# Hybrid attention layer on one core: a power and one Newton step for the token norms, group weights on VectorE, and an earlier copy of the heads

## The chip, the cores and the metric

The kernel runs on 1 core of one Trainium2 chip. The metric is device time in microseconds (us) of one execution; the lower the better. The engines are named as in the profile: PE (TensorE), DVE (VectorE), ACT (ScalarE), POOL (GpSimd) and SP (the queue that issues the DMAs). Each engine works through its own list of instructions in order and waits on semaphores.

## The reference, cut to what matters

```python
# layer 0: x is (4, 128, 64, 64); N = 4096 positions per image
h = group_norm(x, norm_w, norm_b)
q, k, v = h @ Wq + bq, h @ Wk + bk, h @ Wv + bv
attn = softmax(q @ k.T * C ** -0.5)              # over all 4096 positions
x = x + (attn @ v) @ Wo + bo
# layer 1, on tokens t of 128 channels
_ln_t(v) = (v - mean(v)) / sqrt(var(v) + 1e-5)   # over the 128 channels of a token
n = _ln_t(t); q, k, v = n @ Wq.T + bq, ...
t = t + (q @ k_window.T) / sqrt(128) @ v_window   # linear attention, blocks of 256 with windows
n = _ln_t(t); p = softmax(n @ router_w + router_b); top 2 of 8 experts, renormalised
t = t + sum over the two of p_i * (n @ expert_w[i] + expert_b[i])
```

Two token norms per tile therefore need 1/sqrt(var + 1e-5), each for 512 tokens, held as 128 partitions x 4.

## The kernel before, in words

The work is cut into 32 tiles of 512 positions (`NALL`), 8 to an image. A tile is 16 slots: in a slot PE computes scores of 128 queries against 1024 keys, so four slots (`NG`) make one row group of queries. Every engine runs its own loop `for slot in range(END)`, and tables such as `SCORE_AT`, `HEADS_AT`, `TOTAL_AT` and `SIDE_AT` say which jobs stand in which slot. The order in which the loop body names the jobs is the order on that engine; nothing but semaphores ties the engines.

What happens to one slot of scores: PE fills one of two PSUM banks (L978, six matmuls); DVE takes the negated maximum (`take_max`, L724); ACT exponentiates (`exponentiate`, L463), which gives the bank back to PE two slots on; five slots later (`DELAY`) ACT scales the result into the high fp16 part (`split_high`, L474), DVE makes the low part (`split_low`, L734), and SP issues a DMA that turns both. PE multiplies them with the values (`values`, L996 to L998) into the accumulator `psO`.

The scale of `split_high` is the group weight. In the slot in which a group ends, DVE joins the four maxima (L728), ACT makes the rescaling (`part_scales`, L454), and POOL sums the row sums (`join_sums`, L330 to L334). One slot later DVE inverts the total (`invert_total`, L740) and POOL multiplies the inverse into the rescaling (`part_weights`, L339). ACT waits for that with its next `split_high` of a new group.

After the 16 slots of values of a tile, ACT copies `psO` out (`copy_heads`, L481, to `osb`). PE's first values matmul of the next tile, one slot later, waits for `heads_copied`. In ACT's loop `copy_heads` stands behind the slot's `part_scales`, `exponentiate` and the key, value and query copies.

The side work of a finished tile (`side(n, j)`, j = 0 to 15 by slot) follows in the slots of later tiles: adding the residual (POOL L324), the first token norm (k = 0, one tile later: sums in ACT at j = 1, squares L501 at j = 2, 1/sqrt at j = 3, the scaling `ln_scale` L509 at j = 5, PE's `turn_norm` L1012 at j = 6), keys, queries and windows, the second token norm (k = 1, three tiles later: squares at j = 3, 1/sqrt at j = 5, needed by the gate logits L796 at j = 10), and four tiles later the eight experts: PE spreads a gate (L1079), DVE multiplies (`gate_input`, L832), PE multiplies with the expert's weights (L1083).

The 1/sqrt of a token norm is split. DVE's `ln_seed` (L747) scales and shifts the sums and makes a bit seed (`rsqrt_seed`, L295, L297, L298); POOL's `ln_rsqrt` runs three Newton steps of four operations each (`rsqrt_newton`, L304 to L310), every one of which waits for the one before, and for k = 0 the offset (L351). The group norm of layer 0 uses the same two helpers, on DVE alone, and is not touched.

Of the kernel before, what the change touches and what calls it, by code (L numbers as in the profile page):

```python
# [5 lines left out]
def conv_attn_hybrid_kernel(nc, x, norm_w, norm_b, wq, bq, wk, bk, wv, bv_rows, wo, bo,  # L6
# [4 lines left out]
    ALU = mybir.AluOpType  # L11
# [3 lines left out]
    B, C, N = x.shape  # L15
# [24 lines left out]
    TOP = 32768.0  # L40
    PTOP = 16384.0
    RSQRT_SEED = float(0x5F3759DF)
    RSQRT_STEPS = 16
    SETUP_STEPS, WEIGHT_STEPS = 26, 21
    PREP_STEPS = NCH + 23
    GATE_STEPS = 8
# [4 lines left out]
    with ctx:  # L51
        def sb(name, shape, dt=fp32):
            return ctx.enter_context(nc.sbuf_tensor(name, shape, dt))
# [10 lines left out]
        sel = sb("sel", [P, E, P], bf16)  # L64
        lower = sb("lower", [P, E * E])
        halves = sb("halves", [P, 4])
        edges = sb("edges", [P, 2, 4])
        wq_s, wk_s, wvo_s = (sb(n, [P, P]) for n in ("wq_s", "wk_s", "wvo_s"))
        wq1_s = sb("wq1_s", [P, P])
# [244 lines left out]
        @block.gpsimd  # L314
        def _(pool):
            nc.gpsimd.memset(ones, 1.0).then_inc(consts_made, 1)
            nc.gpsimd.memset(halves[:, :], 1.5).then_inc(consts_made, 1)
            nc.gpsimd.memset(sel[:, :, :], 0.0).then_inc(consts_made, 1)
            nc.gpsimd.memset(eb_s[:, :], 0.0).then_inc(consts_made, 1)

            def residual(m):
                pool.wait_ge(heads_copied, m + 1)
                pool.wait_ge(residual_loaded, 16 * (m + 1))
                nc.gpsimd.tensor_tensor(tt[:, m % 2, :], osb, tt[:, m % 2, :], ALU.add).then_inc(layer0_out, 1)  # L324

            def join_sums(t):
                p = t % 2
                pool.wait_ge(parts_scaled, t + 1)
                pool.wait_ge(probs_made, NG * t + NG)
                nc.gpsimd.tensor_tensor(prod[:, p, :], rowsum[:, p, :], rescale[:, p, :], ALU.mult).then_inc(total_made, 1)  # L330
                pool.wait_ge(total_made, 3 * t + 1)
                nc.gpsimd.tensor_tensor(prod[:, p, 0:2], prod[:, p, 0:2], prod[:, p, 2:4], ALU.add).then_inc(total_made, 1)
                pool.wait_ge(total_made, 3 * t + 2)
                nc.gpsimd.tensor_tensor(total[:, p:p + 1], prod[:, p, 0:1], prod[:, p, 1:2], ALU.add).then_inc(total_made, 1)  # L334

            def part_weights(t):
                p = t % 2
                pool.wait_ge(inverse_made, t + 1)
                nc.gpsimd.tensor_scalar(weight[:, p, :], rescale[:, p, :], inverse[:, p:p + 1], PTOP, ALU.mult,  # L339
                                        ALU.mult).then_inc(weights_made, 1)  # L340

            def ln_mean(k, m):
                pool.wait_ge(summed[k], m + 1)
                nc.gpsimd.tensor_scalar(nmean[k][:, :], tsum[k][:, :], -1.0 / C, None, ALU.mult).then_inc(mean_made[k], 1)

            def ln_rsqrt(k, m):
                s = [rsm[k][:, i, :] for i in range(4)]
                assert rsqrt_newton(nc.gpsimd, s, rsqrt_step[k], RSQRT_STEPS * m, 4, halves[:, :]) == RSQRT_STEPS
                if k == 0:
                    pool.wait_ge(rsqrt_step[0], RSQRT_STEPS * (m + 1))  # L350
                    nc.gpsimd.tensor_tensor(noff[:, :], nmean[0][:, :], s[3], ALU.mult).then_inc(offset_made, 1)  # L351

            def mask_edges(m):
                pool.wait_ge(l1_kv_stored, 2 * m + 2)
                for s in (0, 1):
                    last = nc.gpsimd.tensor_tensor(v3[:, :, 2 * s, :], v3[:, :, 1, :],
                                                   edges[:, s, :].unsqueeze(2).to_broadcast([P, 4, P]), ALU.mult)
                last.then_inc(edges_masked, 1)

            def break_ties(m):  # L360
                pool.wait_ge(compared, m + 1)
                nc.gpsimd.tensor_tensor(equal[:, :, :], equal[:, :, :],
                                        lower[:, :].unsqueeze(1).to_broadcast([P, 4, E * E]), ALU.mult).then_inc(tie_step, 1)
                pool.wait_ge(tie_step, m + 1)
                nc.gpsimd.tensor_tensor(above[:, :, :], above[:, :, :], equal[:, :, :], ALU.add).then_inc(tied, 1)

            def gate_parts(m):
                pool.wait_ge(weighed, m + 1)
                if m:
                    pool.wait_ge(gates_turned, m)  # L370
                part = [gparts[:, :, :].rearrange("p a (r n) -> p a r n", n=GROW)[:, :, :, q * E:(q + 1) * E]
                        for q in range(GPARTS)]
                nc.gpsimd.tensor_tensor(gt4[:, :, GPARTS, :], gt4[:, :, 0, :],
                                        rsm[1][:, 3, :].unsqueeze(2).to_broadcast([P, 4, E]), ALU.mult).then_inc(part_step, 1)
                pool.wait_ge(part_step, 4 * m + 1)
                nc.gpsimd.tensor_copy(part[0], gt4[:, :, :, :]).then_inc(part_step, 1)
                pool.wait_ge(part_step, 4 * m + 2)
                nc.gpsimd.tensor_tensor(gr[:, :, :, :], gt4[:, :, :, :], part[0], ALU.subtract).then_inc(part_step, 1)
                pool.wait_ge(part_step, 4 * m + 3)
                nc.gpsimd.tensor_copy(part[1], gr[:, :, :, :]).then_inc(part_step, 1)  # L380
                pool.wait_ge(part_step, 4 * m + 4)
                nc.gpsimd.tensor_tensor(part[2], gr[:, :, :, :], part[1], ALU.subtract).then_inc(parted, 1)

            def side(n, j):
                if has(n, 1):
                    if j == 0:
                        residual(n - 1)
                    if j == 1:
                        ln_mean(0, n - 1)
                    if j == 3:  # L390
                        ln_rsqrt(0, n - 1)
                    if j == 9:
                        mask_edges(n - 1)
                if has(n, 3):
                    if j == 0:
                        ln_mean(1, n - 3)
                    if j == 5:
                        ln_rsqrt(1, n - 3)
                    if j == 11:
                        break_ties(n - 3)  # L400
                    if j == 13:
                        gate_parts(n - 3)

            pool.wait_ge(consts_loaded, CONSTS)
            pool.wait_ge(consts_made, 4)
            for slot in range(END):
                if slot - 1 in TOTAL_AT:
                    part_weights(TOTAL_AT[slot - 1])
                if slot in TOTAL_AT:
                    join_sums(TOTAL_AT[slot])  # L410
                if slot in SIDE_AT:
                    side(*SIDE_AT[slot])

        @block.scalar
        def _(act):
# [156 lines left out]
            for slot in range(END):  # L572
                if slot - DELAY in SCORE_AT:
                    split_high(*SCORE_AT[slot - DELAY])
                if slot in SCORE_AT:
                    n, i = SCORE_AT[slot]
                    if i % NG == NG - 1:
                        part_scales(n, i)
                    exponentiate(n, i)
# [5 lines left out]
                    query_high(QUERY_AT[slot])  # L585
                if slot in CENTRE_AT:
                    store_centred(CENTRE_AT[slot])
                if slot in HEADS_AT:
                    copy_heads(HEADS_AT[slot])
                if slot in NORM_AT:  # L590
                    normalise(*NORM_AT[slot])
                if slot in SIDE_AT:
# [3 lines left out]
        def _(dve):  # L596
# [140 lines left out]
            def invert_total(t):  # L737
                dve.wait_ge(total_made, 3 * t + 3)
                p = t % 2
                v.reciprocal(inverse[:, p:p + 1], total[:, p:p + 1]).then_inc(inverse_made, 1)  # L740

            def ln_seed(k, m):
                dve.wait_ge(squared[k], m + 1)
                if k == 1 and m:
                    dve.wait_ge(parted, m)
                s = [rsm[k][:, i, :] for i in range(4)]
                v.tensor_scalar(s[0], tsq[k][:, :], 1.0 / C, LN_EPS, ALU.mult, ALU.add).then_inc(rsqrt_step[k], 1)  # L747
                dve.wait_ge(rsqrt_step[k], RSQRT_STEPS * m + 1)
                rsqrt_seed(v, s, rsqrt_step[k], RSQRT_STEPS * m, 1)

            def l1_keys_values(m, i):
                dve.wait_ge(l1_kv_made, 2 * m + i + 1)
# [87 lines left out]
            def side(n, j):  # L840
# [3 lines left out]
                    if j == 9:  # L844
                        result(n - 4)
                if has(n, 1):
                    if j == 3:
                        ln_seed(0, n - 1)
                    if j in (7, 8):
                        l1_keys_values(n - 1, j - 7)  # L850
                    if j in (10, 11):
                        add_windows(n - 1, j - 10)
                if has(n, 3):
                    if j == 5:
                        ln_seed(1, n - 3)
                    if j == 10:
                        gate_logits(n - 3)
                    if j == 11:
# [333 lines left out]
```

## Time and profile before

| | |
|---|---|
| median of 3 runs | 2152.53 us (2152.06 to 2152.56) |
| the profiled execution's own time | 2152.65 us |
| its span, from the first to the last instruction | 2150.7 us |
| PE busy | 2015.6 us (94%) |
| DVE busy | 1804.1 us (84%) |
| ACT busy | 1599.2 us (74%) |
| POOL busy | 586.7 us (27%) |
| mean granted TensorE clock | 0.988 of full speed |

The busy shares are averages over the span. Its first 40 us are set-up, up to about 300 us the side work of the first tiles is joined step by step, and from about 2040 us on there are no more scores and only side work is left.

### The profile page before, as it was taken

The page shows a single profiled execution, that of the slowest core. Times are in us where ns is not written, and L with a number is a line of the kernel's source. Part 1 is how long each engine was busy: PE and PEld are TensorE (multiplying, and loading weights), DVE is VectorE, ACT ScalarE, POOL GpSimd, SP SyncE. Part 2 cuts the span into 40 slices and gives each one's busy share as a digit, 9 for nine tenths or more (in the row PEclk, how much of TensorE's full clock was granted, in tenths as well). Part 3 has the DMA queues.
Part 4 walks back from the last instruction along what each step waited for, and adds up shares of the span by engine and source line. Part 5 has one row for each costly group of instructions (what it writes and reads, how often), then busy time and mean ns, then how long its engine had stood idle before and what let it go on. Part 6 is the DMA issues. An engine that isn't in the chain of part 4 may idle for free.

```text
span 2150.7 us, 34945 instructions
## 1 busy us (share of the span) xinstructions
PE 2015.6 (94%) x11815; PEld 1283.7 (60%) x11903; DVE 1804.1 (84%) x3204; ACT 1599.2 (74%) x3122; POOL 586.7 (27%) x1704
## 2 busy tenths in 40 slices
PE   4888999999999999999999999999999999999976
PEld 1555566665666666665666666666566666666642
DVE  4887898898898888898888888989888888888834
ACT  3887787778777778878677887777777877788620
POOL 0011132332223332332222322232222233323332
PEclk9999999999999999999999999999999999999987
DMA  2798887776788777886677888886668887778800
GB/s 68 143 173 159 153 157 155 145 138 123 138 156 150 146 147 152 150 154 133 123 138 150 157 152 154 152 150 135 123 128 152 152 147 142 147 148 146 156 23 15
DMA packets 1083173, 297.47 MB, mean 138 GB/s; under 512 B 1068156, under 2 KB 1070684, under 8 KB 1082996
## 3 DMA queue, kind: packets, MB, share of 16 engines
q1 hardware_dynamic: 1081268, 294.78, 73.1%
q8 instruction: 95, 1.56, 0.3%
q14 instruction: 82, 0.67, 0.1%
q10 hardware_dynamic: 1728, 0.46, 0.1%
HBM read 18.35 MB, written 8.39 MB: 12 GB/s over the span
## 4 chain that ended last, share of the span: by engine, by line
PE 47%; DVE 21%; ACT 17%; issue 10%; POOL 5%; DMA 1%; ACTq 0%; DVEq 0%; POOLq 0%
PE psS L978 14%; DVE probs L724 9%; PE ps L1083 7%; ACT probs L463 7%; PE psO L996 5%; PE psO L997 5%; PE psO L998 5%; ACT split L474 4%; DVE split L734 4%; PE ps L1034 3%; PE ps L1024 2%; PE ps L1079 2%; ACT y L501 2%; POOL rsm L308 1%; DVE zg L832 1%
## 5 line engine op out<-in xcount | busy, mean ns | idle before, releaser
L463 ACT ACTIVATE probs<-psS,nb,sc 128x1024 f32<-128x1024 f32 x512 | 614.0, 1199 | 251.0 <-DVE probs L724 250.5
L734 DVE SCALAR_TENSOR_TENSOR split<-probs,weight,split 128x1024 f16<-128x1024 f32 x512 | 675.2, 1319 | 92.2 <-ACT split L474 86.3
L724 DVE TENSOR_SCALAR_CACHE_REDUCE probs<-psS,nsc 128x1024 bf16<-128x1024 f32 x512 | 655.1, 1280 | 101.3 <-PE psS L978 94.2
L474 ACT ACTIVATE split<-probs,weight 128x1024 f16<-128x1024 f32 x512 | 586.1, 1145 | 88.5 <-POOL weight L339 87.4
L996 PE MATMUL psO<-turned_p,vh 128*128 128x256 f16 x2048 | 559.5, 273 | 23.7 <-ACT zg L481 23.7
L997 PE MATMUL psO<-turned_p,vh 128*128 128x256 f16 x2048 | 559.2, 273 | 0.0
L998 PE MATMUL psO<-turned_p,vl 128*128 128x256 f16 x2048 | 559.0, 273 | 0.0
L978 PE MATMUL psS<-kh,qh 128*128 128x512 f16 x1024 | 305.7, 380 | 10.9 <-ACT probs L463 7.4
L978 PE MATMUL psS<-kh,ql 128*128 128x512 f16 x1024 | 305.5, 380 | 0.0
L978 PE MATMUL psS<-kl,qh 128*128 128x512 f16 x1024 | 305.5, 380 | 0.0
L1083 PE MATMUL ps<-zg,ew_s 128*128 128x512 f32 x512 | 268.1, 606 | 11.7 <-DVE zg L832 9.3
L996 PEld LDWEIGHTS psO<-turned_p,vh 128*128 128x128 f16 x2048 | 201.1, 98 | 116.2 <-ACT zg L481 37.4
L330 POOL TENSOR_TENSOR prod<-rowsum,rescale 128x4 f32<-128x4 f32 x128 | 31.2, 244 | 872.5 <-ACT probs L463 872.5
L997 PEld LDWEIGHTS psO<-turned_p,vh 128*128 128x128 f16 x2048 | 200.8, 98 | 83.2 <-issue 16.2
L998 PEld LDWEIGHTS psO<-turned_p,vl 128*128 128x128 f16 x2048 | 200.7, 98 | 23.5
L832 DVE TENSOR_TENSOR zg<-ps,t 128x512 f32<-128x512 f32 x256 | 174.4, 681 | 36.8 <-PE ps L1079 35.3
L978 PEld LDWEIGHTS psS<-kh,qh 128*128 128x128 f16 x1024 | 98.2, 98 | 144.7 <-issue 92.8
L978 PEld LDWEIGHTS psS<-kh,ql 128*128 128x128 f16 x1024 | 100.4, 98 | 121.5 <-issue 1.1
L978 PEld LDWEIGHTS psS<-kl,qh 128*128 128x128 f16 x1024 | 100.4, 98 | 121.5 <-issue 1.1
L304 POOL TENSOR_TENSOR rsm<-rsm 128x4 f32<-128x4 f32 x192 | 62.5, 325 | 169.0 <-DVE rsm L298 159.0
L1083 PEld LDWEIGHTS ps<-zg,ew_s 128*128 128x128 f32 x512 | 97.8, 196 | 14.6 <-issue 3.6
L463 ACT ACTIVATION_READ_ACCUMULATOR probs<-psS,nb,sc 128x1 f32 x512 | 98.4, 192 | 0.0
(175 smaller groups left out, 2333.0 us busy)
## 6 DMA issues: line engine op xcount, KB each, us to landing
h<-x_in SPq DMA_DIRECT2D x32, 256.0 KB, 3.8
turned_p<-split SPq DMA_TRANSPOSE x512, 4.3
tt<-x_in SPq DMA_DIRECT2D x32, 256.0 KB, 3.8
out<-ob SPq DMA_DIRECT2D x32, 256.0 KB, 3.0
ew_s<-expert_w SPq DMA_DIRECT2D x1, 512.0 KB
wkv_s<-l_wkvT SPq DMA_DIRECT2D x1, 128.0 KB
bkv_s<-l_bkv_rows SPq DMA_DIRECT2D x1, 128.0 KB
turned_p<-c_sel SPq DMA_DIRECT2D x1, 96.0 KB
```

The lines of the kernel that those rows point to most:

```text
L304: eng.tensor_tensor(s[1], s[3], s[3], ALU.mult).then_inc(step, 1)
L463: nc.scalar.activation(probs[:, k % RP, :], bank("scores", k), ACT.Exp, scale=sc[:, :], bias=nb[:, t % 2, g:g + 1], accum_out=rowsum[:, t ...
L474: nc.scalar.activation(split[:, k % RH, 0, :], probs[:, k % RP, :], ACT.Copy, scale=weight[:, t % 2, g:g + 1]).then_inc(high_split, 1)
L724: v.tensor_scalar(probs[:, k % RP, 0:KG // 2].bitcast(bf16), bank("scores", k), nsc[:, :], None, ALU.mult, ALU.min, accum_out=nb[:, t % 2, ...
L734: v.scalar_tensor_tensor(split[:, k % RH, 1, :], probs[:, k % RP, :], weight[:, t % 2, g:g + 1], split[:, k % RH, 0, :], ALU.mult, ALU.sub ...
L832: v.tensor_tensor(zg[:, e % 2, :], ps2[:, :], t1[:, m % 2, :], ALU.mult).then_inc(gated, 1)
L978: last = mm(dst[:, half * T:(half + 1) * T], q[:, n % 2, query], key[:, at:at + T], start=first, stop=final)
L996: mm(dst, vh[:, kt, :], high, start=(kt == 0), stop=False)
L997: mm(dst, vh[:, kt, :], low, start=False, stop=False)
L998: last = mm(dst, vl[:, kt, :], high, start=False, stop=(kt == KT - 1))
L1034: last = mm(ps0[:, 0:3 * P], k3[:, 2 * i + u, :], v3[:, 2 * i + u, :, :].rearrange("p a n -> p (a n)"), start=(u == 0), stop=(u == 1))
L1083: mm(ps1[:, :], ew_s[:, e, :], zg[:, e % 2, :], start=False, stop=(e == E - 1)).then_inc(expert_done, 1)
```

## The change

Four edits:

1. **1/sqrt of the token norms.** DVE's `ln_seed` goes. POOL waits for the squares itself, scales and shifts them, raises them to the power -0.5 (a `tensor_tensor` with `ALU.pow` against a tile of -0.5), and does one Newton step: 7 operations on POOL in place of 4 on DVE and 12 on POOL.
2. **Group weights.** `part_weights` moves from POOL to DVE, right behind the reciprocal in `invert_total`, with a wait on the reciprocal.
3. **Heads.** In ACT's loop `copy_heads` moves from behind `exponentiate` and the copies to the place right behind `split_high`, ahead of `part_scales` and `exponentiate` of the same slot.
4. One more small tile, `exponent`, set by a `memset` at the start.

```diff
-    RSQRT_STEPS = 16
+    RSQRT_STEPS = 7
...
+            nc.gpsimd.memset(exponent[:, :], -0.5)
...
-            def part_weights(t):
-                p = t % 2
-                pool.wait_ge(inverse_made, t + 1)
-                nc.gpsimd.tensor_scalar(weight[:, p, :], rescale[:, p, :], inverse[:, p:p + 1], PTOP, ALU.mult,
-                                        ALU.mult).then_inc(weights_made, 1)
...
             def ln_rsqrt(k, m):
+                pool.wait_ge(squared[k], m + 1)
+                if k == 1 and m:
+                    pool.wait_ge(parted, m)
+                step, base = rsqrt_step[k], RSQRT_STEPS * m
+                var, square, half, scale = (rsm[k][:, i, :] for i in range(4))
+                nc.gpsimd.tensor_scalar(var, tsq[k][:, :], 1.0 / C, LN_EPS, ALU.mult, ALU.add).then_inc(step, 1)
+                pool.wait_ge(step, base + 1)
+                nc.gpsimd.tensor_tensor(scale, var, exponent[:, :], ALU.pow).then_inc(step, 1)
+                nc.gpsimd.tensor_scalar(half, var, -0.5, None, ALU.mult).then_inc(step, 1)
+                pool.wait_ge(step, base + 3)
+                nc.gpsimd.tensor_tensor(square, scale, scale, ALU.mult).then_inc(step, 1)
+                pool.wait_ge(step, base + 4)
+                nc.gpsimd.tensor_tensor(square, square, half, ALU.mult).then_inc(step, 1)
+                pool.wait_ge(step, base + 5)
+                nc.gpsimd.tensor_tensor(square, square, halves[:, :], ALU.add).then_inc(step, 1)
+                pool.wait_ge(step, base + 6)
+                nc.gpsimd.tensor_tensor(scale, scale, square, ALU.mult).then_inc(step, 1)
...
-                if slot - 1 in TOTAL_AT:
-                    part_weights(TOTAL_AT[slot - 1])
...
             for slot in range(END):
                 if slot - DELAY in SCORE_AT:
                     split_high(*SCORE_AT[slot - DELAY])
+                if slot in HEADS_AT:
+                    copy_heads(HEADS_AT[slot])
...
-                if slot in HEADS_AT:
-                    copy_heads(HEADS_AT[slot])
...
                 v.reciprocal(inverse[:, p:p + 1], total[:, p:p + 1]).then_inc(inverse_made, 1)
-
-            def ln_seed(k, m):
-                dve.wait_ge(squared[k], m + 1)
-                if k == 1 and m:
-                    dve.wait_ge(parted, m)
-                s = [rsm[k][:, i, :] for i in range(4)]
-                v.tensor_scalar(s[0], tsq[k][:, :], 1.0 / C, LN_EPS, ALU.mult, ALU.add).then_inc(rsqrt_step[k], 1)
-                dve.wait_ge(rsqrt_step[k], RSQRT_STEPS * m + 1)
-                rsqrt_seed(v, s, rsqrt_step[k], RSQRT_STEPS * m, 1)
+                dve.wait_ge(inverse_made, t + 1)
+                v.tensor_scalar(weight[:, p, :], rescale[:, p, :], inverse[:, p:p + 1], PTOP, ALU.mult,
+                                ALU.mult).then_inc(weights_made, 1)
...
-                    if j == 3:
-                        ln_seed(0, n - 1)
...
-                    if j == 5:
-                        ln_seed(1, n - 3)
```

## Rows read from the trace of the kernel before

**Rows 1.** The page: span; busy time, share and instructions of PE.

```profile
span 2150.7 us, 34945 instructions
PE 2015.6 (94%) x11815; PEld 1283.7 (60%) x11903; DVE 1804.1 (84%) x3204; ACT 1599.2 (74%) x3122; POOL 586.7 (27%) x1704
```

**Rows 2.** Busy time by stretch (us, instructions), then granted clock, DMA share, GB/s.

```profile
40.00:300.00 260.00, 230.52 (x1401) 144.36 (x1399) 214.10 (x326) 202.38 (x340) 44.73 (x143) 0.97 0.81 148
300.00:2040.00 1740.00, 1692.96 (x10093) 1091.91 (x10175) 1527.01 (x2703) 1365.05 (x2682) 512.02 (x1467) 1.00 0.78 145
```

**Rows 3.** Waits of the whole span: engine, line, releaser, us, times, longest.

```profile
PE psO L996 <- ACT zg L481: 23.7, 28, 1.6
...
PE ps L1012 <- ACT y L509: 12.8, 4, 3.8
...
PE ps L1083 <- DVE zg L832: 9.3, 17, 0.6
...
ACT split L474 <- POOL weight L339: 87.4, 88, 3.3
```

**Rows 4.** Timeline at the end of a tile: start, us, instruction, idle before, releaser.

```profile
1318.58 1.14 ACT L474 ACTIVATE split<-probs,weight 128x1024 f16<-128x1024 f32 x1
...
1319.82 1.19 ACT L463 ACTIVATE probs<-psS,nb,sc 128x1024 f32<-128x1024 f32 x1
...
1320.50 0.59 PE L978 MATMUL psS<-kh,ql 128*128 128x512 f16 x2
...
1321.00 0.76 ACT L481 ACTIVATE zg<-psO,cols,vsc 128x512 f32<-128x512 f32 x1
...
1321.82 0.28 PE L996 MATMUL psO<-turned_p,vh 128*128 128x256 f16 x1 [0.73 <-ACT zg L481]
```

**Rows 5.** Timeline around the first token norm of the same tile.

```profile
1338.48 1.28 DVE L734 SCALAR_TENSOR_TENSOR split<-probs,weight,split 128x1024 f16<-128x1024 f32 x1 [0.42 <-ACT split L474]
1338.62 1.21 POOL L308 TENSOR_TENSOR rsm<-rsm,halves 128x4 f32<-128x4 f32 x1
...
1339.68 0.15 DVE L740 RECIPROCAL inverse<-total 128x1 f32<-128x1 f32 x1
...
1341.47 0.27 POOL L339 TENSOR_SCALAR weight<-rescale,inverse 128x4 f32<-128x4 f32 x1
...
1341.77 1.15 ACT L474 ACTIVATE split<-probs,weight 128x1024 f16<-128x1024 f32 x1 [2.14 <-POOL weight L339]
...
1344.01 1.64 ACT L509 ACTIVATE y<-xt,noff,rsm 128x128 f32<-128x128 f32 x4
...
1345.72 1.02 PE L1083 MATMUL ps<-zg,ew_s 128*128 128x512 f32 x2 [0.54 <-DVE zg L832]
...
1346.58 0.60 PE L1012 MATMUL ps<-ident,y 128*128 128x128 f32 x4
```

**Rows 6.** Groups by line and shape: busy us, mean ns of one, idle before.

```profile
L356 POOL TENSOR_TENSOR v<-v,edges 128x512 f32<-128x512 f32 x64 | 65.3, 1041 | 44.6 <-DVE v L756 44.6
...
L747 DVE TENSOR_SCALAR rsm<-tsq 128x4 f32<-128x4 f32 x64 | 10.2, 160 | 1.1 <-ACT y L501 1.1
...
L631 DVE TENSOR_SCALAR sc<-ipw 128x1 f32<-128x1 f32 x1 | 0.2, 214 | 0.0
```

**Rows 7.** DVE's line L734: ns min/median/max, first and last start.

```profile
L734 DVE SCALAR_TENSOR_TENSOR split<-probs,weight,split x512: 1271/1283/2091, 58.3 to 2039.3; 128x1024 f16<-128x1024 f32 x171
```

**Rows 8.** Timeline after an early tile's token norm, as the pipeline fills.

```profile
153.16 1.11 PE L1012 MATMUL ps<-ident,y 128*128 128x128 f32 x4 [3.80 <-ACT y L509]
...
154.07 1.06 PE L978 MATMUL psS<-kh,qh 128*128 128x512 f16 x2
```

**Rows 9.** Timeline of the last tile's first token norm.

```profile
2063.46 0.17 DVE L747 TENSOR_SCALAR rsm<-tsq 128x4 f32<-128x4 f32 x1 [1.08 <-ACT y L501]
...
2064.19 0.20 POOL L304 TENSOR_TENSOR rsm<-rsm 128x4 f32<-128x4 f32 x1 [2.45 <-DVE rsm L298]
...
2067.78 1.65 ACT L509 ACTIVATE y<-xt,noff,rsm 128x128 f32<-128x128 f32 x4 [2.81 <-POOL noff L351]
```

More of the change, by code:

```diff
@@ L66, in conv_attn_hybrid_kernel @@
         halves = sb("halves", [P, 4])
+        exponent = sb("exponent", [P, 4])
         edges = sb("edges", [P, 2, 4])
@@ L346, in ln_rsqrt @@
             def ln_rsqrt(k, m):
+                pool.wait_ge(squared[k], m + 1)
[15 more added lines that the diff above has]
+                nc.gpsimd.tensor_tensor(scale, scale, square, ALU.mult).then_inc(step, 1)
                 s = [rsm[k][:, i, :] for i in range(4)]
-                assert rsqrt_newton(nc.gpsimd, s, rsqrt_step[k], RSQRT_STEPS * m, 4, halves[:, :]) == RSQRT_STEPS
                 if k == 0:
```

## The prediction

> **What bounds the kernel now.** I read the page first: the span is 2150.7 us and PE is busy for 2015.6 us of it [rows 1], so all that can be won without touching PE's work is its 135 us of idle time. The second view is busy time by stretch. From 300 to 2040 us PE is busy 1693 of 1740 us and DVE 1527 [rows 2]: PE is the bound and has 47 us of idle time there, and DVE, the next, has 12% to spare. From 40 to 300 us PE idles for 29 us [rows 2]. What is left, 59 us, lies in the set-up and in the drain after 2040 us. The third view is PE's waits over the whole span [rows 3]: 23.7 us for the copy of the heads (28 times), 12.8 us for the scaled tokens of the first norm (4 times), 9.3 us for the gated input of an expert (17 times). All three end at something that this change touches, so I followed one of each in the timeline.
>
> The execution whose rows are used took 2152.65 us, 1.9 us more than its span, and 0.1 us more than the median of 2152.53; the sum is made against 2152.65.
>
> **Part 1, the heads.** At the end of a tile ACT ends a split at 1319.72, exponentiates from 1319.82, and copies the heads from 1321.00 to 1321.76; PE has started its last score matmuls at 1320.50, is through with them some 0.6 us later, and starts the values at 1321.82 after 0.73 us of idle time [rows 4]. With the copy right behind the split it runs from about 1319.7 to 1320.5, ahead of PE's arrival at 1321.1, and the wait goes. The margin is 0.6 us, so a wait twice as long as this one is also covered, since what the copy no longer stands behind is the 1.2 us exponential, its read-out and the rescaling. What is queued behind the copy is that exponential: it starts up to 0.76 us later. It hands its bank back to PE only for the slot after next, and between lie PE's values of the next slot, so I cost it at nothing; should PE be at that bank sooner, it costs up to 0.76 us in each of 28 tiles, 21 us, the loss end of this part. ACT's own total does not change. The gain end is the whole of the row: I take 23 of the 23.7 us [rows 3].
>
> **Part 2, group weights on DVE.** 128 operations leave POOL and come to DVE. There is no row of a 128x4 product with one pointer and one constant on DVE: from below it is 160 ns (two constants), from above 214 ns (two pointers on 128x1) [rows 6]. I take 0.21 us and 0.03 us for the wait on the reciprocal: 128 x 0.24 = 31 us more on DVE. Against it DVE loses the four seed operations of 64 norms, at 160 ns and more each [rows 6]: 64 x 0.7 = 45 us with their gaps. DVE ends some 14 us lighter, which by itself buys nothing while PE is the bound.
> What counts is where the weights stood. ACT waits 87.4 us for them, 88 times, up to 3.3 us at once [rows 3]. Once per tile the reciprocal is done at 1339.83, but POOL is in the middle of its Newton steps, the weights come at 1341.74, and ACT has stood for 2.14 us [rows 5]. That delay goes on to DVE's low split and its gated input, and PE stands 0.54 us for it at 1345.72 [rows 5]; this is one of the 17 waits that make 9.3 us. On DVE the weights would be there at 1340.1, 1.6 us sooner: three times the delay that reaches PE. I take all 9 us. The ends: nothing, if DVE is late there for its own load, and 9.3 us.
>
> **Part 3, the power.** On POOL 12 Newton operations plus an offset become 7 plus the offset. In the drain, where nothing disturbs them, the first Newton operation starts at 2064.19 and ACT gets the offset at 2067.78: 3.6 us for 13, or 0.28 us for each with its hand-over; DVE's seed ahead of it took from 2063.46 to 2064.19 [rows 9]. So 4.3 us from the squares to the offset become 7 x 0.28 = 2.0 us (six known operations and the offset) plus the power, P. No row shows a power. From below P is the 0.20 us of another 128x4 operation [rows 9]; from above I have only a plain POOL operation on 128 times as much data, 1.04 us [rows 6], and a software power may lie above it. I take P = 0.6 us, nearer to the 128x4 rows as the data are so few. The chain is then 2.6 us, 1.7 us shorter, and it also begins without DVE's queue. The new waits of POOL on the squares hold up only POOL's next joining of sums, four or two slots later.
> In full flow this hides: PE turns the scaled tokens at 1346.58 and has not waited for them [rows 5]. It shows in two places. While the pipeline fills, PE waits for the scaled tokens three times, 10.5 us, the fourth of the 12.8 us being in the drain [rows 3], the first of them 3.80 us at 153.16; and right after it a pair of score matmuls takes 1.06 us where it takes 0.59 in full flow [rows 8, 4]. The granted clock has fallen to its lower level, 1.2 GHz, after that wait; the mean clock of 0.97 over 260 us [rows 2] makes some 14 us at half speed, two such falls, each costing PE about 3.4 us. Ahead of each wait stands the same late group weight, so both parts shorten it, by some 2.4 us: 3 x 2.4 = 7.2 us. Whether the clock then holds is open; I take one fall of the two, 3.4 us. Together 10.6 us, between 5 and 17. In the drain the norm of the last tile stands on the path and ACT waits 2.81 us for it [rows 9]; I take 2 us, between 0 and 4.
>
> A POOL operation that starts while DVE is in its low split is held until that ends: the Newton operation at 1338.62 took 1.21 us in place of 0.20, and DVE's split ended at 1339.76 [rows 5]. By the Trainium skill, "SBUF — State Buffer", section "SBUF: two separate sides", the two share a port pair under an exclusive lock, and whichever starts first holds it for its whole instruction; the trace agrees, also the other way round, with splits of up to 2091 ns for a median of 1283 [rows 7]. By that rule fewer POOL operations help a little, which leaves the sum as it is, but a long power would stop DVE as well, and that goes into the third rival.
>
> **The sum.** 23 + 9 + 10.6 + 2 = 44.6 us. I take 3.6 us back for small waits of PE that are now covered by the larger ones, since DVE's 12% of slack is not evenly spread. That makes 41 us, and 2152.65 - 41 is about 2111.6; I forecast 2111.5 us.
>
> **The rivals.**
> *The heads do not pay.* The stall at the tile's start is only the place where PE waits for an ACT and DVE that are late at the tile's end, and PE then waits for the same lateness at its next bank. For it: DVE's share in full flow is 88% and ACT's place is set by DVE. Against it: the copy alone ends 1.3 us sooner by order, not by load [rows 4]. The other parts remain: 2152.6 - 22 = 2131 us.
> *Nothing measurable.* Each stall taken away comes back at another engine. Against it: 47 us of idle time in 1740 [rows 2] lie mostly in named waits, and those end at the moved work [rows 3]. 2152 us.
> *The power is slow.* The place is POOL's queue. The power can begin when the sums are joined, at about 1336.8, and six known operations and the offset take 2.0 us. PE turns the tokens at 1346.58 and ACT's scaling before it takes 1.64 us [rows 5], so PE first waits at P = 6.1 us, and from there each us costs PE 1 us in every one of 32 tiles. The gain of 41 us is used up at 1.3 us more, P = 7.4. At P = 9 us the time is 2111.5 + 32 x 2.9 = 2204 us. For it: a power is software on that engine and no row bounds it, and while it runs it would hold DVE's splits by the rule above. Against it: 4 values per partition, where 512 values cost 1.04 us in plain arithmetic [rows 6]; P = 7.4 would be 37 times the 0.20 us row.
> *More than summed.* Both clock falls go and every small hand-over behind the stalls too: 2111.5 - 14 = 2097 us or a little less.
>
> **How the numbers follow.** The forecast with its own spread (2100 to 2124 us) has 62%, more than summed 10%, the heads that don't pay (2124 to 2145) 17%, nothing measurable 4%, the slow power or an ACT held by the early copy so that it costs more than all else brings 7%. A measurement of this kernel can tell a change of about 0.2%, 4.3 us, from none. Faster by more than that: 90%; within it: 3%; slower: 7%. The range takes the forecast, most of more than summed and the near part of the heads case: 2094 to 2136 us.
>
> **What would show it.** Right: the wait of L996 for L481 is gone or below 5 us; ACT's wait for the weights falls from 87.4 us to below 40 and names DVE, with none over 1 us; the waits of L1083 for L832 below 3 us; the waits of L1012 before 300 us below 2 us each; PE's idle time between 300 and 2000 us falls from 2.7% to about 1%; DVE has some 14 us less to do. Wrong: PE waits for `probs` at L978 in the slot after the heads (rival one); the power lasts over 2 us in POOL's rows, and above 6 us L1012 waits in every tile (rival three); PE's idle share stays while the names of its waits change (rival two).

## The result and the profile after

The changed kernel takes 2138.95 us (2138.05 to 2139.45), the kernel before 2152.45 us: 13.5 us less, a ratio of 0.9936 with a 95% interval of 0.9923 to 0.9950. The forecast was 2111.5 us, between 2094 and 2136 us. The direction was right; the gain was a third of the 41 us forecast.

The page of the changed kernel, its span and the busy time, share and instructions of PE, DVE, ACT and POOL, and then two lines of the view by stretch (us; PE, PEld, DVE, ACT and POOL busy; granted clock, DMA share, GB/s), as in [rows 1, 2]:

```profile
span 2136.6 us, 34370 instructions
PE 2007.4 (94%) x11815; PEld 1279.5 (60%) x11903; DVE 1833.2 (86%) x3076; ACT 1597.5 (75%) x3122; POOL 537.4 (25%) x1257
...
40.00:300.00 260.00, 234.48 (x1464) 148.02 (x1464) 228.11 (x341) 213.84 (x365) 40.79 (x110) 1.00 0.87 156
300.00:2040.00 1740.00, 1692.42 (x10097) 1092.64 (x10179) 1547.35 (x2587) 1353.24 (x2660) 469.18 (x1074) 1.00 0.77 145
```

Two things stand out. From 300 to 2040 us PE is idle for 47.6 us, where it was 47.0 us before: in full flow (the stretch with scores in every slot) nothing was won. The time came from the fill, where PE's idle time fell from 29.5 to 25.5 us and the granted clock stays at 1.00 instead of 0.97: the fourth copy of the heads, which started at 302.80 us before, starts at 290.21 us now. That is 12.6 us of the 14.1 us by which the profiled span is shorter. And DVE, which should have had 14 us less to do, has 29 us more.

The waits of the whole span, which answer to [rows 3] (engine, line, releaser, us, times, longest). L997 is the values matmul that was L996, L1013 the turning of the scaled tokens (L1012), L1080 the spreading of a gate (L1079), L485 the high split (L474), L326 the residual add (L324) and L753 the group weight, now on DVE:

```profile
PE ps L1080 <- DVE zg L837: 27.7, 30, 1.8
...
PE ps L1080 <- ACT gT L554: 12.0, 25, 1.3
...
PE ps L1013 <- ACT y L520: 7.0, 4, 2.2
...
PE psO L997 <- ACT zg L492: 1.1, 3, 0.4
```

```profile
POOL tt L326 <- DMA tt<-x_in: 40.9, 29, 2.1
...
ACT split L485 <- DVE weight L753: 39.4, 107, 1.7
```

The heads wait of 23.7 us is gone (1.1 us), the wait at the first norm fell from 12.8 to 7.0 us, and of the 9.3 us at the expert's matmul (L1083, now L1084) no wait for DVE is left. But PE now waits 27.7 us for a gated input of DVE, 30 times, where it was 8.3 us, and 12.0 us for the copy of the gates, where it was 0.5 us. Last, POOL's residual add waits for its own load in 29 tiles, where it was one: something has set it free to start as soon as the load lands.

The two groups that carry the costs in question, by line and shape (busy us, mean ns):

```profile
L753 DVE TENSOR_SCALAR weight<-rescale,inverse 128x4 f32<-128x4 f32 x128 | 52.4, 409 | 4.6
```

```profile
L351 POOL TENSOR_TENSOR rsm<-rsm,exponent 128x4 f32<-128x4 f32 x64 | 66.6, 1040 | 5.3
```

The weight costs DVE 409 ns in the mean, although its median is 230 ns; its longest takes 1286 ns. The power costs 1.04 us each time.

And here is the collision, in the tile whose copy of the heads starts at 1306.66 us (timeline: start, us, instruction, idle before, releaser):

```profile
1309.57 0.38 PE L1080 MATMUL ps<-gT,sel 128*128 128x512 bf16 x1 [0.39 <-ACT gT L554]
...
1310.36 1.28 DVE L745 SCALAR_TENSOR_TENSOR split<-probs,weight,split 128x1024 f16<-128x1024 f32 x1 [0.42 <-ACT split L485]
...
1310.95 1.82 POOL L326 TENSOR_TENSOR tt<-zg,tt 128x512 f32<-128x512 f32 x1 [1.25 <-DMA tt<-x_in]
...
1311.56 0.15 DVE L751 RECIPROCAL inverse<-total 128x1 f32<-128x1 f32 x1
...
1311.76 1.04 DVE L753 TENSOR_SCALAR weight<-rescale,inverse 128x4 f32<-128x4 f32 x1
...
1312.71 0.68 DVE L837 TENSOR_TENSOR zg<-ps,t 128x512 f32<-128x512 f32 x1
...
1313.45 0.39 PE L1080 MATMUL ps<-gT,sel 128*128 128x512 bf16 x1 [0.89 <-DVE zg L837]
```

The load lands at 1310.9 and the residual add starts. DVE's split stands in its way until 1311.64, so that it takes 1.82 us in place of the 1.28 us that it took in every tile before. DVE's weight starts at 1311.76, inside it, and ends at 1312.80, just behind the end of the residual add at 1312.77: 1.04 us in place of 0.23. The gated input behind it is late by the same 0.8 us, and PE stands for 0.89 us. From this copy of the heads to the next are 61.23 us, and before the change most tiles took 61.1 to 61.4 us: the 0.73 us for the heads [rows 4] and the 0.54 us at the expert [rows 5] have been swapped for 0.89 and 0.39 us.

Why had this not been so before? In POOL's queue the group weight stood ahead of the residual add of the same slot, so the add could only start when the weight was done. Moving the weight off POOL took away an order that nobody had written down. It also shows that semaphores are not all that ties the engines, as I had put it in describing the kernel: no semaphore stands between the residual add and the weight.

### The profile page after: what moved, and what is told of

It is laid out like the page before. It is cut to its first block, busy times and chain, and to the rows that moved or that the text cites. A ratio compares the mean times of both kernels' runs of the same rounds, so it can differ in the third digit from the quotient of the medians.

```text
span 2136.6 us, 34370 instructions
## 1 busy us (share of the span) xinstructions
PE 2007.4 (94%) x11815; PEld 1279.5 (60%) x11903; DVE 1833.2 (86%) x3076; ACT 1597.5 (75%) x3122; POOL 537.4 (25%) x1257
## 4 chain that ended last, share of the span: by engine, by line
PE 58%; DVE 22%; ACT 11%; issue 8%; DMA 1%; POOL 1%; ACTq 0%; POOLq 0%; DVEq 0%
PE psS L979 17%; PE ps L1084 10%; DVE probs L735 8%; DVE split L745 7%; PE psO L997 6%; PE psO L999 6%; PE psO L998 6%; ACT probs L474 3%; ACT split L485 3%; PE ps L1035 3%; PE ps L1025 2%; PE ps L1080 2%; PE ps L1018 1%; PE ps L1053 1%; DVE zg L837 1%
## 5 line engine op out<-in xcount | busy, mean ns | idle before, releaser
L474 ACT ACTIVATE probs<-psS,nb,sc 128x1024 f32<-128x1024 f32 x512 | 615.1, 1201 | 282.8 <-DVE probs L735 281.6
L485 ACT ACTIVATE split<-probs,weight 128x1024 f16<-128x1024 f32 x512 | 585.8, 1144 | 40.8 <-DVE weight L753 39.4
L997 PE MATMUL psO<-turned_p,vh 128*128 128x256 f16 x2048 | 558.2, 273 | 1.4 <-ACT zg L492 1.1
L1084 PE MATMUL ps<-zg,ew_s 128*128 128x512 f32 x512 | 266.8, 604 | 3.3 <-issue 0.4
L997 PEld LDWEIGHTS psO<-turned_p,vh 128*128 128x128 f16 x2048 | 200.7, 98 | 85.2 <-issue 11.2
L1080 PE MATMUL ps<-gT,sel 128*128 128x512 bf16 x198 | 77.8, 393 | 40.2 <-DVE zg L837 27.7
L1084 PEld LDWEIGHTS ps<-zg,ew_s 128*128 128x128 f32 x512 | 97.4, 195 | 14.1 <-issue 3.4
L369 POOL TENSOR_TENSOR v<-v,edges 128x512 f32<-128x512 f32 x64 | 65.3, 1041 | 153.8 <-DVE v L761 153.8
```

Source lines behind the costliest of these rows:

```text
L474: nc.scalar.activation(probs[:, k % RP, :], bank("scores", k), ACT.Exp, scale=sc[:, :], bias=nb[:, t % 2, g:g + 1], accum_out=rowsum[:, t ...
L485: nc.scalar.activation(split[:, k % RH, 0, :], probs[:, k % RP, :], ACT.Copy, scale=weight[:, t % 2, g:g + 1]).then_inc(high_split, 1)
L997: mm(dst, vh[:, kt, :], high, start=(kt == 0), stop=False)
L1080: mm(ps2[:, :], sel[:, e, :], gT[:, :], start=True, stop=True).then_inc(gate_spread, 1)
L1084: mm(ps1[:, :], ew_s[:, e, :], zg[:, e % 2, :], start=False, stop=(e == E - 1)).then_inc(expert_done, 1)
```

## The experiments

Two theories. **A, the collision:** the residual add, freed by the move of the weights, holds DVE's weight once a tile. **B, the load:** DVE carries some 30 us of weights and is simply too full. Each kernel was timed beside the kernel before.

| kernel | median us | ratio (95% interval) | won |
|---|---|---|---|
| early heads alone | 2131.47 | 0.9901 (0.9886 to 0.9916) | 21.1 |
| power alone | 2136.24 | 0.9921 (0.9908 to 0.9935) | 16.4 |
| weights on DVE alone | 2146.97 | 0.9973 (0.9962 to 0.9983) | 5.6 |
| heads and power | 2115.45 | 0.9825 (0.9811 to 0.9838) | 37.2 |
| heads and weights | 2144.67 | 0.9966 (0.9954 to 0.9979) | 7.6 |
| power and weights | 2140.23 | 0.9946 (0.9934 to 0.9959) | 12.1 |
| all three (the changed kernel) | 2138.95 | 0.9936 (0.9923 to 0.9950) | 13.5 |
| all three, add behind the weight | 2117.54 | 0.9841 (0.9828 to 0.9855) | 34.8 |
| heads, power, 256 more reciprocals | 2121.19 | 0.9856 (0.9842 to 0.9869) | 31.1 |
| heads, power, weights on ACT | 2116.77 | 0.9837 (0.9824 to 0.9851) | 34.8 |
| heads, power, first norm one slot later | 2123.04 | 0.9869 (0.9856 to 0.9883) | 28.5 |
| all three, add behind the weight, gates first | 2121.08 | 0.9858 (0.9844 to 0.9871) | 30.5 |
| heads, power, norm later, gates first | 2123.74 | 0.9871 (0.9858 to 0.9884) | 27.8 |

"Won" is against the median of the kernel before that was timed with it (2152.45 us for the changed kernel; 2152.61, 2152.3 and 2151.53 us for the others).

### One part at a time

**Early heads alone.** In ACT's loop of the kernel before:

```diff
                 if slot - DELAY in SCORE_AT:
                     split_high(*SCORE_AT[slot - DELAY])
+                if slot in HEADS_AT:
+                    copy_heads(HEADS_AT[slot])
...
-                if slot in HEADS_AT:
-                    copy_heads(HEADS_AT[slot])
```

> The kernel before with the early copy of the heads alone; weights and norms as before. Theory A (what the changed kernel loses is a collision between POOL's residual add, which now starts when its load lands, and the group weight on DVE): here POOL's queue still puts the group weight ahead of the residual add, so there is no collision; PE's 23.7 us for the heads go, some 12 us come back as waits for the gates copy (gT), which now stands behind a later exponential; 2138 to 2143 us. Theory B (DVE's extra load eats the gain): DVE has no extra load here, so nearly all of the 23.7 us is won, 2129 to 2133 us. Theory C (the heads stall only hid another limit): 2149 to 2153 us.

Measured: 2131.47 us, 21.1 us won; of the 23.7 us for the heads nearly all. The wait for the gates is 4.8 us, 5 times, not the 12 us I expected, so most of the gates' wait in the changed kernel is not the price of this edit. The time is within what theory B named and below what A did. It doesn't speak against the collision, as the weights stay on POOL here; what was wrong in A's range was those 12 us.

**Weights on DVE alone.** `part_weights` goes from POOL's loop into `invert_total`, nothing else.

> The kernel before with the group weights on DVE alone. Theory A: the late copy of the heads and the late load let the residual add start about where DVE's weight stands, so some weights are held there too; the mean of the weight on DVE is above 0.3 us. The stall of 2.1 us per tile behind the Newton steps goes, also in the fill: 8 to 14 us won, 2139 to 2145 us, two thirds of it before 300 us. Theory B: DVE carries 52 us more and loses none, so little is won or it is slower, 2148 to 2156 us.

Measured: 2146.97 us, 5.6 us won, between the ranges of the two theories. The weight takes 392 ns in the mean, and the residual add (L324 in this kernel) waits for its load:

```profile
POOL tt L324 <- DMA tt<-x_in: 55.7, 29, 2.8
```

So the collision comes with this part alone, in 24 of the tiles, without the early heads. PE's wait for the heads even grew from 23.7 to 30.4 us.

**Power alone.** The new `ln_rsqrt` with the heads late and the weights on POOL.

> The kernel before with the power and one Newton step alone; heads late, weights on POOL behind it. The chain on POOL is 7 operations with one of 1.04 us, about 1 us shorter than 12, and it starts without DVE's seed. Theory A: the stall of the weights behind it shrinks from 2.1 to about 1 us, worth a few us in the fill and at the expert's input: 2145 to 2150 us. Theory B: DVE is 45 us lighter, so this is the part that wins, 2140 us or less.

Measured: 2136.24 us, 16.4 us won, two to six times what I gave it under A and within what B named. The expert's matmul no longer waits for the gated input (9.3 us before), and ACT waits 67.3 us for the weights in place of 87.4 us. How much of the 16.4 us comes from that shorter stall and how much from DVE's lighter load was not separated; DVE's busy time from 300 to 2040 us is 1508 us, 19 us less than before, in a stretch that holds somewhat more work.

**Heads and power, weights on POOL.** The changed kernel with one part undone:

```diff
+            def part_weights(t):
...
             for slot in range(END):
+                if slot - 1 in TOTAL_AT:
+                    part_weights(TOTAL_AT[slot - 1])
...
-                dve.wait_ge(inverse_made, t + 1)
-                v.tensor_scalar(weight[:, p, :], rescale[:, p, :], inverse[:, p:p + 1], PTOP, ALU.mult,
-                                ALU.mult).then_inc(weights_made, 1)
```

> The changed kernel with the group weights back on POOL, ahead of the residual add in its queue. Theory A: no weight is held by the residual add, because POOL does one after the other; PE's wait for the gated input after the heads (27.7 us over the run) falls below 12 us and the time is below the changed kernel's 2138.95 us in spite of the weights behind the power: 2128 to 2136 us. Theory B: DVE is some 52 us lighter than in the changed kernel, 2125 us or less. If the place of the weights on DVE is what wins, it is slower than 2138.95 us.

Measured: 2115.45 us, 23.5 us below the changed kernel. That is below A's range and within B's, so this run by itself doesn't decide between them; PE's waits for the gated input fell to 6.0 us, as A asked. The gains of the two parts add up (21.1 + 16.4 = 37.5, measured 37.2 us). The chain of waits of this kernel, merged, in the tile from 1300 us on is PE's work nearly from end to end, and the stretch from 300 to 2040 us has 25 us of idle time for PE in place of 47:

```profile
1300.37 1.29 PE psS L984 x6
1303.19 0.86 PE ps L1089 x2
1304.05 0.44 PE ps L1012 x4
1304.49 1.29 PE psS L984 x6
1307.31 0.86 PE ps L1089 x2
1308.17 1.29 PE psS L984 x6
...
300.00:2040.00 1740.00, 1714.98 (x10231) 1108.05 (x10314) 1515.98 (x2506) 1365.35 (x2719) 506.39 (x1214) 1.00 0.78 146
```

A tile takes 59.9 us, 1.3 us less than before.

### The pairs with the weights

> The kernel before with the early heads and the weights on DVE, without the power. Early heads alone gave 2131.5 us, weights alone 2147.0 against 2152.6 us. Theory A: with early heads the residual add starts when its load lands and holds the weight as in the changed kernel, so the two don't add up: about 26 held weights, 2140 to 2150 us. If the two gains add up (the collision belongs to the power), 2126 us.

Measured: heads and weights 2144.67 us, 7.6 us won where the parts alone sum to 26.7. In the trace 25 weights are held, and PE waits 28.6 us, 30 times, for the gated input. The collision needs no power.

> The changed kernel with the copy of the heads back in its late place: power and weights on DVE. Alone they gave 16.4 and 5.6 us. Theory A: the weights alone already had 24 held weights with late heads, and that loss is inside their 5.6 us; the power's gain came in part from the same stall of the weights, so the sum is less than 22 us: 2134 to 2142 us. If the early heads are what brings the collision about, 2130 us or less.

Measured: power and weights 2140.23 us, 12.1 us won where the parts sum to 22.0. In the trace 23 weights are held and PE waits 30.8 us for the heads. So the weights on DVE are worth 5.6 us alone, and cost 4.3 us beside the power, 13.5 beside the heads and 23.5 beside both. In the traces of all four kernels in which weights are held, the usual tile takes 61.2 to 61.3 us, whatever else was cleared, as in the kernel before (61.2 us); without held weights it takes 60.7 us with the power, 60.4 us with the early heads and 59.9 us with both. The more the other stalls are cleared, the more of the held time PE sees.

### The collision against the load

**The residual add behind the weight.** The changed kernel with one wait more on POOL; the weights stay on DVE and DVE's work is the same:

```diff
             def residual(m):
                 pool.wait_ge(heads_copied, m + 1)
                 pool.wait_ge(residual_loaded, 16 * (m + 1))
+                if m + 1 < NALL:
+                    pool.wait_ge(weights_made, (SLOTS * (m + 1) + 11) // NG + 1)
```

> The changed kernel with one wait more: POOL's residual add waits until DVE has made the group weight of that slot. Theory A (the residual add holds the weight on DVE): none of the 26 weights is held, the mean of L753's kind falls from 0.41 to below 0.26 us, PE's 27.7 us for the gated input fall below 12 us, and the time falls by 18 to 24 us to 2115 to 2121 us. Theory B (DVE's extra work, about 30 us of weights, is what costs): only the held time itself goes from DVE, but the work stays; 2132 to 2140 us. If the later residual add delays the token norm instead, slower than 2139 us.

Measured: 2117.54 us, 21.4 us less than the changed kernel, by adding a wait. The weight's group (L755 here), and the stretch of full flow, where PE's idle time is now 22.9 us:

```profile
L755 DVE TENSOR_SCALAR weight<-rescale,inverse 128x4 f32<-128x4 f32 x128 | 30.0, 234 | 4.6
...
300.00:2040.00 1740.00, 1717.14 (x10251) 1101.08 (x10250) 1532.20 (x2601) 1357.21 (x2694) 470.97 (x1098) 1.00 0.77 145
```

The mean is 234 ns instead of 409, PE's waits for the gated input fell from 27.7 to 4.9 us, and the wait for the gates from 12.0 to 6.6 us with them. That is theory A: all of DVE's work is still there, and the time is not.

**More load without the weights.** In the kernel with heads and power:

```diff
                 v.reciprocal(inverse[:, p:p + 1], total[:, p:p + 1]).then_inc(inverse_made, 1)
+                for i in range(2):
+                    v.reciprocal(spare[:, i:i + 1], total[:, p:p + 1])
```

> The kernel with early heads, the power and the group weights on POOL (2115.5 us), plus two more reciprocals on DVE in each row group, written to a spare tile: 256 operations of 0.155 us, 40 us of work, more than the weights would add on DVE, in the same place. Theory A: one or two us, 2115 to 2119 us. Theory B: what the weights cost, some 20 us: 2132 to 2140 us.

Measured: 2121.19 us, 5.7 us more. That is above what I gave A and far from the 20 us of B. But the test was weaker than I had meant it to be: the reciprocals partly overlap their neighbours, and DVE's busy time rose from 1779.7 to 1796.2 us, by 16.5 us and not by 40. The weights on DVE, none of them held, make it 1808.3 us (the run with the add behind the weight), 28.6 us more.

**How much is left for the load.** The starts of ACT's copies of the heads cut each profiled execution in three: up to the fourth copy (the fill), from there to the last copy (28 tiles, nearly all in full flow), and the rest. Won against the kernel before (302.80, 1752.99 and 94.96 us), in us, with the usual length of a tile (the median of the 28 gaps from the fourth copy on):

| kernel | fill | full flow | rest | tile |
|---|---|---|---|---|
| early heads alone | 2.3 | 17.0 | 1.8 | 60.4 |
| power alone | 3.8 | 12.0 | 1.1 | 60.7 |
| weights alone | 6.0 | -1.4 | 1.4 | 61.2 |
| heads and power | 4.9 | 28.8 | 3.0 | 59.9 |
| all three | 12.6 | -1.7 | 3.3 | 61.2 |
| all three, add behind the weight | 14.2 | 18.1 | 3.3 | 60.4 |
| heads, power, 256 more reciprocals | 6.9 | 23.6 | 1.5 | 60.1 |
| heads, power, weights on ACT | 8.5 | 25.3 | 3.1 | 60.1 |

Each row is one execution, so a microsecond either way says nothing. In full flow the changed kernel lies 30.5 us behind the one with heads and power. The added wait gives 19.8 of them back, about as much as the weights were held (28.4 us for 26 weights that take 0.23 us each unheld, so 22.4 us). The other 10.7 us stay although nothing is held. The reciprocals cost 5.2 us in full flow for 16.5 us of DVE's time, and at that rate the weights' 28.6 us would cost 9 us: by this estimate the rest is mostly the load, and theory B is right for about a third of the loss in full flow (what the later start of the residual add costs was not measured by itself). It hardly shows in the total time, because the weights on DVE win 9.3 us in the fill (14.2 against 4.9).

### Looking for a better kernel

**The weight on ACT.** ACT makes the weight ahead of its first split of a group; the factor 16384 goes into POOL's last sum.

```diff
                 if g == 0:
-                    act.wait_ge(weights_made, t + 1)
+                    act.wait_ge(inverse_made, t + 1)
+                    nc.scalar.activation(weight[:, t % 2, :], rescale[:, t % 2, :], ACT.Copy,
+                                         scale=inverse[:, t % 2:t % 2 + 1]).then_inc(weights_made, 1)
+                    act.wait_ge(weights_made, t + 1)
```

> Early heads, power, and the group weight computed on ACT, which is the engine that waits for it; no DVE operation and no place in POOL's queue. 128 operations of 0.3 us more on ACT. If the weights are best off any engine that shares a port with POOL: 2106 to 2115 us. If ACT's extra 38 us make it late: 2118 to 2130 us.

Measured: 2116.77 us, between my two ranges; the interval of its ratio overlaps that of heads and power, and it can't be told from it. Here too the residual add starts at its load (37.0 us of waits), but nothing of DVE's weights is left to hold, and PE waits for the gated input only 6.0 us. So neither the early residual add nor the move of the weights off POOL does much harm by itself: what costs is the two beside each other. The trace also shows that the add doesn't hold every DVE operation. The gated input (L838 here) stands in the same place:

```profile
1240.30 1.71 POOL L326 TENSOR_TENSOR tt<-zg,tt 128x512 f32<-128x512 f32 x1 [1.30 <-DMA tt<-x_in]
...
1240.84 0.67 DVE L838 TENSOR_TENSOR zg<-ps,t 128x512 f32<-128x512 f32 x1
```

In 22 tiles it lies wholly inside the add and takes 0.67 to 0.69 us, its usual length.

**The first norm one slot later.** `ln_rsqrt(0, n - 1)` at j = 4 in place of 3, behind the group weight of that slot.

> Early heads, power, group weights on POOL (2115.5 us), with the first norm's power one slot later on POOL, behind the group weight, which then no longer stands behind it. In full flow PE is already on every step of the chain, so little is left; in the fill ACT's wait of up to 2.8 us for the weight goes: 2108 to 2115 us. If the later norm reaches PE's turn_norm, slower: 2118 us or more.

Measured: 2123.04 us, 7.6 us slower than heads and power. ACT's wait for the weights fell from 67.2 to 39.0 us, but PE's weight loads now wait for the scaled tokens once per tile (30.9 us, 29 times, in place of 12.3 us, 5 times). This is my second case, the later norm that reaches PE. But those weight loads run beside PE's matmuls, and the usual tile takes 59.9 to 60.0 us in both kernels. In the traces full flow loses 4.9 us (23.9 us won in place of 28.8), most of it between the sixth and the seventh copy of the heads of an image (63.8 us in place of 62.9) and before the last copy of all (48.0 us in place of 46.3): the chain has too little slack only there.

**The gates first.** ACT's copy of the gates right behind the copy of the heads, in two kernels.

> The changed kernel with the residual add behind the weight (2117.5 us) and ACT's copy of the gates right behind the copy of the heads, ahead of the exponential. The changed kernel had PE waiting 12.0 us (25 times) for the gates: if that wait was the price of the early heads copy, it goes: 2107 to 2113 us. If the exponential, another 0.6 us later, is what PE then waits for: 2117 us or more.

> Early heads, power, weights on POOL, the first norm one slot later, and the copy of the gates ahead of the exponential. The sum of the two: 2104 to 2112 us.

Measured: 2121.08 and 2123.74 us; 3.5 us slower than without it in the first, no difference in the second, and neither gain that I expected. The waits for the gates are gone from the upper part of PE's list in both, but in the first PE waits 16.5 us, 29 times, for the gated input in their place (4.9 us without the edit). Why that is so was not followed. No kernel tried is faster than the one with early heads and the power, and the weights where they were; the ones with the added wait and with the weights on ACT can't be told from it.

## Why the prediction was wrong

**Part 1, the heads: right.** Costed at 23 us, measured alone 21.1 us. The exponential behind the copy costs PE nearly nothing, as said: PE's waits for it at L978 are 7.2 us alone, for 7.4 us before.

**Part 2, the weights: this is the step that failed.** I wrote that what counts is where the weights stood, and followed only what had stood ahead of them on POOL, the Newton steps. What stood behind them, the residual add, I did not follow, and so missed that the move changes the start of that add. The part was put at 9 us won, and its low end at nothing won; measured beside the two other parts it is a loss of 23.5 us. The row of the held Newton operation [rows 5] was there and I read it for POOL waiting on DVE; for the other way round I cited the long splits [rows 7], but asked only whether the power would hold DVE, not which POOL operation would stand beside the new DVE operation. The 9 us themselves were the waits for the gated input, and the power alone removes them; what the weights do win, alone 6.0 us, lies in the fill, where I had booked it under part 3. With the collision taken away (the kernel with one wait more) the part changes the total by about nothing, 2117.54 against 2115.45 us: what it wins in the fill it loses in full flow.
A second term of this part was off. The duration of an unheld weight was right (0.21 us taken, median 0.23 us), and the unheld weights add 28.6 us to DVE, near my 31. But the seed operations that went were put at 45 us, and DVE is only 24.8 us less busy without them (1804.1 to 1779.3 us, power alone). That makes 4 us more in place of 14 less, and the held time another 25 us (1808.3 to 1833.2 us): together the 29 us more.

**Part 3, the power: right in the fill, for full flow wrong.** P was put at 0.6 us and is 1.04 us, at the upper end of the rows. The chain in the drain went from 4.3 to some 3.1 us, not 2.6. For the fill I had booked 10.6 us, for this part and the weights together, and measured alone they win 3.8 and 6.0 us there. The three waits of L1012 before 300 us fell from 10.5 us to 8.1 us with the power alone and to 4.7 us in the changed kernel. The granted clock, which fell to its lower level (1.2 GHz) for 6.8 us at two of them, still falls with the power alone, for 3.4 us at each of the three, and doesn't fall in the changed kernel. The drain was put at 2 us, and the changed kernel wins 3.3 us behind the last copy of the heads. What I had wrong is "in full flow this hides": the power alone wins 12.0 us there, where PE's idle time falls from 47.0 to 35.1 us, and I had put that at nothing.

**The sum.** The three parts measured alone sum to 43.1 us; the forecast's sum was 44.6. That this is so near is luck: the weights alone won 5.6 us of the 9 in another place, and the power won more than its share. And it was a sum of parts that do not all add: heads and power do (37.2 of 37.5 us), the weights on DVE with either do not. The 3.6 us taken back for new small waits had no mechanism behind them, and none of my four rivals had a new wait of PE on DVE behind a held weight; measured, PE's waits at the spreading of a gate rose from 8.3 to 27.7 us for the gated input and from 0.5 to 12.0 us for the copy of the gates. The rival that stalls merely return elsewhere got 4% and was right for full flow: 47.0 and 47.6 us idle. The slow power was wrong: it needed 7.4 us.

Signs that I named: the heads' wait below 5 us (right, 1.1), ACT's wait for the weights below 40 us (39.4) with none over 1 us (wrong, 1.7), the waits of L1083 below 3 us (right, none), L1012 before 300 us below 2 us each (right, 1.8 at most), PE's idle share from 300 to 2000 us near 1% (wrong, 2.6%; it had been 2.5%, the 2.7% that I gave is the share from 300 to 2040 us), DVE 14 us lighter (wrong, 29 us heavier).

## What to carry to other kernels

When an operation is moved out of an engine's queue, follow what stood behind it as closely as what stood ahead of it: it now starts earlier, and it may start beside something that it holds up. A wait added in the right place (here one on POOL) can be worth more than one removed: 21.4 us. And where several stalls of one loop are cleared together, test the pairs, since a new small stall shows its whole price only when the others no longer cover it. Last, compare where in the run a part wins and loses: here a gain of 9.3 us in the fill hid a loss of 10.7 us in full flow.

## What the runs showed of the hardware

- A POOL `tensor_tensor` holds up a DVE `tensor_scalar` that starts while it runs, both on fp32 in SBUF, though the latter has one tensor input and four values per partition: 26 weights of the changed kernel overlapped a residual add and took 28.4 us together, 1.09 us each, where an undisturbed one takes 0.23 us. The Trainium skill, "SBUF — State Buffer", section "SBUF: two separate sides", gives the exclusive lock for DVE operations in a 2-port mode or with two SBUF inputs. The trace agrees that one waits for the other; whether the weight ran in such a mode no run shows. A DVE `tensor_tensor` with one input in PSUM and one in SBUF (the gated input) was not held: 22 of them inside a residual add took 0.67 to 0.69 us in the run with the weights on ACT.
- A power of 128x4 values on GpSimd takes 1.04 us (1037 to 1045 ns over 64 of them), five times a multiplication of that size (0.20 us).
